# Layer-norm strips of the next stage: prepared inside the projection loop, or at the stage boundary from a bf16 copy

## What was changed

- `xscr`, the strip as loaded, goes from float32 to bf16. Its load moves from ScalarE's queue to GpSimd's, which converts on the way; the weight slabs are loaded by that queue as well, in the order of the program.
- `hoist_next` and the split into `prep_ln` and `prep_tr` go. One `prep_block` loads, normalizes and transposes a strip; it is called for all 8 strips of a stage at the stage's boundary.
- `xnscr`, the normalized strips, goes from 6 buffers to 2 and to another place in SBUF.
- The loads of K for the first two key/value heads of the attention wait in addition for the stores of V and Q and for the last transpose.
- The later stage's strip loads use semaphores dX instead of dY, and the Q projections all wait for the last copy into `xnT2`.

```diff
-    xscr = sb("xscr", [128, 2, D], F32, A1_OFF)
-    xnscr = sb("xnscr", [128, 6, D], BF16, A3_OFF + 8 * KB)
+    xscr = sb("xscr", [128, 2, D], BF16, A1_OFF)
+    xnscr = sb("xnscr", [128, 2, D], BF16, A1_OFF + 2 * D * 2)
...
-    def prep_ln(strip_src, pbi, is_first):
-        par = pbi % 2
-        sl = pbi % NXN
+    def prep_block(strip_src, par, xnT_slot, col0, is_first):
         war = [WAR.get(("xscr", par), ("vLN", 0))]
...
-        p.op("scalar", lambda s, strip_src=strip_src, par=par: s.dma_start(
+        p.op("gpsimd", lambda g, strip_src=strip_src, par=par: g.dma_start(
             xscr[:, par, :], strip_src), waits=war, inc=f"dX{par}", incn=16)
         dx = (f"dX{par}", p.v(f"dX{par}"))
         ar = ln_stats(xscr[:, par, :], par, first_waits=[dx])
-        nv = ln_norm(xnscr[:, sl, :], xscr[:, par, :], par, ar,
-                     extra=[WAR.get(("xnscr", sl), ("mTR", 0))])
+        nv = ln_norm(xnscr[:, par, :], xscr[:, par, :], par, ar,
+                     extra=[WAR.get(("xnscr", par), ("mTR", 0))])
         WAR[("xscr", par)] = ("vLN", nv)
-        return nv
-
-    def prep_tr(pbi, xnT_slot, col0, nv):
-        sl = pbi % NXN
         ev = transpose_strip(
-            xnscr[:, sl, :], IC,
+            xnscr[:, par, :], IC,
...
-    def hoist_next(si):
-        if si + 1 >= NSTG:
-            return
-        for k, (src, gi, col0) in enumerate(stages[si + 1]):
-            if k < NXN:
-                pbi = bases[si + 1] + k
-                nvs[pbi] = prep_ln(src, pbi, is_first=False)
-
-    for pair in range(NG1 // 2):
-        xn_ok = stage_boundary(pair)
-        hoist_next(pair)
+        for gi in range(2):
+            grp = 2 * pair + gi
+            evs = []
+            for j in range(GA1):
+                blk = grp * GA1 + j
+                evs.append(prep_block(xbt[blk], pb % 2, gi, j * 128,
+                                      is_first=(pair == 0 and gi == 0 and j == 0)))
+                pb += 1
+            xn_ok[gi] = ("vEV", evs[-1])
         for o in range(KVOC):
...
-    a2_ok = stage_boundary(NSTG - 1)
+    for gi in range(2):
+        for j in range(OWNG):
+            prep_block(xow[gi * OWNG + j], pb % 2, gi, j * 128, is_first=False)
+            pb += 1
+    a2_ok = ("vEV", p.v("vEV"))
...
+        if kv < 2:
+            kwaits += list(A1_V) + list(A2_Q) + [("mTR", A_TR_DONE)]
```

More of the change, by code:

```diff
@@ L184, in build @@
     pt = ctx.enter_context(nc.psum_tensor("pt", [128, 8, 128], BF16))
-    for s_ in ("dCst", "dX0", "dX1", "dY0", "dY1", "dW0", "dW1", "dW2",
+    for s_ in ("dCst", "dX0", "dX1", "dW0", "dW1", "dW2",
                "dSK0", "dSK1", "dSV0", "dSV1", "dSQ0", "dSQ1", "dSX0", "dSX1",
@@ L298, in build @@
     p.op("gpsimd", lambda g: g.dma_start(bsb, bcst), inc="dCst", incn=16)
-    NXN = 6
-    def prep_ln(strip_src, pbi, is_first):
-        par = pbi % 2
-        sl = pbi % NXN
+    def prep_block(strip_src, par, xnT_slot, col0, is_first):
         war = [WAR.get(("xscr", par), ("vLN", 0))]
@@ L323, in prep_tr @@
             dst_war=[WAR.get(("xnT", xnT_slot), ("mPE", 0))])
-        WAR[("xnscr", sl)] = ("mTR", p.v("mTR"))
+        WAR[("xnscr", par)] = ("mTR", p.v("mTR"))
         return ev
+    pb = 0
     assert NG1 % 2 == 0
-    stages = []
     for pair in range(NG1 // 2):
[L330 to L341, removed]
-        xn_ok = {}
[L343 to L349, removed]
-    def hoist_next(si):
-        if si + 1 >= NSTG:
-            return
-        for k, (src, gi, col0) in enumerate(stages[si + 1]):
-            if k < NXN:
-                pbi = bases[si + 1] + k
-                nvs[pbi] = prep_ln(src, pbi, is_first=False)
-    for pair in range(NG1 // 2):
-        xn_ok = stage_boundary(pair)
-        hoist_next(pair)
+        xn_ok = {}
+        for gi in range(2):
[7 more added lines that the diff above has]
+            xn_ok[gi] = ("vEV", evs[-1])
         for o in range(KVOC):
@@ L407, in build @@
             mm = proj_ochunk(bank, lambda i, gi=gi: xnT2[:, gi, i, 0:NA2T],
-                             halves, extra=[a2_ok[gi]], nw=NA2T)
+                             halves, extra=[a2_ok], nw=NA2T)
             par = (2 * o + gi) % 2
@@ L566, in build @@
         p.op("gpsimd", lambda g, tb=tb, par=par: g.dma_start(xstrip[:, par, :], xow[tb]),
-             waits=w0, inc=f"dY{par}", incn=16)
-        dx = (f"dY{par}", p.v(f"dY{par}"))
+             waits=w0, inc=f"dX{par}", incn=16)
+        dx = (f"dX{par}", p.v(f"dX{par}"))
         ar = ln_stats(ytm[:, tb, :], par, first_waits=[("vEV", C_EV)])
```

## The program it belongs to

```python
x = x + layernorm(attn(layernorm(x), w_qkv, w_dense))
x = x + layernorm(ffn(layernorm(x), w12, b12, w3, b3))
# attn: 32 query heads, 8 key/value heads of 128, causal; qkv = q @ w_qkv.T, then @ w_dense.T
# ffn:  silu(x1) * x2, [x1, x2] = x @ w12.T + b12, then @ w3.T + b3
# layernorm: (x - mean) / sqrt(var + 1e-5) over the 4096 features
```

## Where the time went without the edit

| | |
|---|---|
| time, median of 2 runs | 5362.23 us (5360.72 to 5363.74) |
| profiled execution, its own time | 5360.35 us |
| its span on the slowest core (core 2) | 5358.8 us |
| spans of the 8 cores | 5346.8 to 5358.8 us |
| mean granted TensorE clock, by core | 0.914 to 0.917 |
| TensorE matmul busy (PE) | 4187.3 us, 78% of the span |
| VectorE busy (DVE) | 1187.9 us, 22% |
| ScalarE busy (ACT) | 974.6 us, 18% |
| GpSimd busy (POOL) | 243.7 us, 5% |

### Profiler output for the unedited kernel

The page is one execution under the profiler, slowest core; times in us unless marked ns, Lnnn a source line. Parts: engine busy times, 40 slices in busy tenths (PEclk is TensorE's granted clock), DMA queues, the critical chain, the costliest instruction groups (busy, mean ns, idle before and its releaser), DMA issues.

```text
span 5358.8 us, 54892 instructions; the slowest of 8 cores (5346.8 to 5358.8 us)
## 1 busy us (share of the span) xinstructions
PE 4187.3 (78%) x20096; PEld 1903.8 (36%) x20096; DVE 1187.9 (22%) x1552; ACT 974.6 (18%) x1603; POOL 243.7 (5%) x463
## 2 busy tenths in 40 slices
PE   2595696684787998888888888871799999988880
PEld 1243243232333443333333333331344444433330
DVE  5403304205102000433333300017200000011116
ACT  0000000000000001888887600000000000000000
POOL 0000000000000000000000000000000000000000
PEclk9897897896997999999999999995899999999995
DMA  4443543444442445222222133333444444333335
GB/s 138 133 85 80 137 81 108 109 79 125 94 85 63 92 98 110 64 61 61 76 61 63 36 63 63 63 67 79 78 76 79 75 75 79 72 62 63 63 59 188
DMA packets 204508, 448.26 MB, mean 84 GB/s; under 512 B 79280, under 2 KB 136624, under 8 KB 194016
## 3 DMA queue, kind: packets, MB, share of 16 engines
q0 software_dynamic: 65760, 243.41, 26.5%
q1 hardware_dynamic: 132736, 117.46, 7.3%
q10 hardware_dynamic: 5760, 83.89, 4.3%
HBM read 637.65 MB, written 50.33 MB: 128 GB/s over the span
## 4 chain that ended last, share of the span: by engine, by line
PE 64%; DVE 13%; ACT 10%; DMA 6%; issue 5%; ACTq 0%; DVEq 0%; SPq 0%; POOL 0%; POOLq 0%
PE pp L281 55%; ACT psl L450 8%; DVE stats L218 5%; PE pt L248 5%; DMA xscr<-xb 3%; PE pp L498 2%; DVE xnT L253 2%; PE pp L504 1%; DMA xstrip<-X2DR 1%; DMA wsl<-wtape 1%; PE pp L442 1%; DVE psl L489 1%; DVE lntmp L514 1%; DVE ydst L632 1%; DMA xscr<-xown 1%
## 5 line engine op out<-in xcount | busy, mean ns | idle before, releaser
L281 PE MATMUL pp<-xnT,wsl 128*128 128x512 bf16 x6144 | 1355.2, 382 | 204.0 <-ACT kstage L371 195.0
L281 PEld LDWEIGHTS pp<-xnT,wsl 128*128 128x128 bf16 x6144 | 598.8, 98 | 936.8 <-issue 239.5
L281 PE MATMUL pp<-xn2T,wsl 128*128 128x512 bf16 x4096 | 887.0, 380 | 2.0 <-DMA wsl<-wtape 1.7
L450 ACT ACTIVATE psl<-pp,bsb 128x512 bf16<-128x512 f32 x1152 | 743.1, 687 | 197.0 <-PE pp L442 193.6
L281 PEld LDWEIGHTS pp<-xn2T,wsl 128*128 128x128 bf16 x4096 | 400.6, 98 | 488.0 <-issue 8.9
L498 PE MATMUL pp<-psl,vsl 128*128 128x512 bf16 x1152 | 442.1, 384 | 127.9 <-DVE psl L489 81.7
L281 PE MATMUL pp<-attn,wsl 128*128 128x512 bf16 x2048 | 454.2, 380 | 4.5 <-DVE attn L519 4.5
L204 POOL DMA_DIRECT2D wsl<-wtape x448 | 237.5, 530 | 4794.5 <-PE pp L281 4750.1
L281 PE MATMUL pp<-x,wsl 128*128 128x512 bf16 x2048 | 452.3, 379 | 1.4 <-DVE x L616 1.4
L504 PE MATMUL pp<-psl,onesb 128*128 128x512 bf16 x1152 | 442.7, 384 | 0.0
L442 PE MATMUL pp<-qsl,ksl 128*128 128x512 bf16 x1152 | 418.3, 381 | 16.5 <-DMA qsl<-QDR 16.5
(11 more groups left out here) (38 smaller groups left out, 1223.3 us busy)
## 6 DMA issues: line engine op xcount, KB each, us to landing
wsl<-wtape POOLq DMA_DIRECT2D x448, 512.0 KB, 5.6
xscr<-xb ACTq DMA_DIRECT2D x32, 2048.0 KB, 8.4
msl<-mtab SPq DMA_DIRECT2D x64, 512.0 KB, 3.5
xscr<-xown ACTq DMA_DIRECT2D x8, 2048.0 KB, 8.3
yout<-ostage SPq DMA_DIRECT2D x8, 2048.0 KB, 8.1
KDR<-kstage SPq DMA_DIRECT2D x64, 128.0 KB, 2.1
VDR<-vtstage SPq DMA_DIRECT2D x64, 128.0 KB, 4.3
QDR<-qstage SPq DMA_DIRECT2D x64, 128.0 KB, 4.6
```

The lines of the kernel that those rows point to most:

```text
L281: p.op("tensor", lambda t, i=i, bank=bank, hs=hs, rhs_fn=rhs_fn, nw=nw: t.matmul(pp[:, bank, 0:nw], wsl[:, hs, i % IC2, :], rhs_fn(i), sta ...
L450: p.op("scalar", lambda s, sbank=sbank, sl3=i % 3: s.activation(psl[:, sl3, :], pp[:, sbank, :], AF.Exp, bias=bsb[:, SHIFT_COL:SHIFT_COL + ...
```

## Expected

The prediction took TensorE's waits at five stage boundaries for VectorE's strips as the limit. Boundaries and stalls fall from 664 to 637 us, restarts and weight waits save 12, attention costs 4: 35 us less, 5327 us, range 5300 to 5352.

## Measured

The kernel now needs 0.74% less time.

| | before | after |
|---|---|---|
| median | 5367.71 us (10 runs) | 5324.57 us (11 runs) |
| lowest | 5358.47 us | 5319.65 us |
| span of the profiled execution, slowest core | 5358.8 us | 5322.2 us |
| projection matmuls (K, V, Q): idle before them | 204.0 us | 5.6 us |
| strip transposes: idle before them | 309.5 us | 474.7 us |

The ratio of the times is 0.9926, with a 95% interval of 0.9913 to 0.9939: 0.74% faster, or about 40 us (33 to 47 us, by the interval). Some executions of these kernels (seven of the 13 of the second experiment, its profiled one among them) ran at a lower granted clock and up to hundreds of microseconds longer; the medians count them, every ratio leaves them out.

What follows compares the result with a forecast made beforehand.

Steps and rivals of the forecast that it cites:

- stalls behind the hoisted strips: In the projection loop, TensorE's waits behind ScalarE's early strip work, 195 us in four stalls of 49 us, go.
- first boundary: Strip preparation ahead of the first stage's matmuls goes from 149 to 141 us, as normalization from bf16 is shorter.
- four later boundaries: Between stages, eight whole strips at 15.5 us replace two whole and six early ones: 80 to 124 us each.
- restarts, busy time of the projection matmuls: TensorE restarts at a low clock once a stage instead of twice, some 1.5 us in each stage.
- waits for weight slabs: In the projection loop, most of TensorE's 9 us of waits for weight slabs, beside the strip loads, should go.
- attention's first K load: At the start of attention, this load now waits for the last Q store of 6 us: 4 us back.
- strongest rival: Strip loads sharing the weight slabs' queue come late: 3 us for each of 40 strips, 120 us, time 5447 us.

Runs made afterwards that it cites:

- the second experiment: The kernel after the change, but with float32 strips, still loaded on GpSimd's queue without conversion; ratio to before 1.0012.

## Review

### Why the prediction was right

**The main cause.** The change took 195 us of waiting out of the projection loop and put about 180 us back at the boundaries. Before, ScalarE had the loads and standard deviations of six strips to do ahead of the first eviction of a K result, and TensorE, its four banks full, stood 49 us in each of four stages. With these six strips behind one K slab each instead of ahead of all, and nothing else changed, the waits for that eviction fell from 195.0 us to none and the kernel took 5204.68 us, 0.9709 of before. Without the early strips, each boundary has eight whole strips: between two stages' matmuls lie 125.4 us and not 80.2 us at the second stage, and over the four later boundaries the difference is 180 us. These two leave 15 us of gain; the smaller terms of the table add 16 us. Dropping the early strips is no gain by itself: with float32 strips loaded by ScalarE, as before, but none prepared early, the kernel took 5410.69 us, 1.009 of before. That the boundaries grew by less than the stalls gave back rests on the bf16 strips and on the other queue.

ScalarE's order was visible in the trace before: TensorE's projection matmuls had 195.0 us of idle time that ended with ScalarE's eviction of a K result (`ACT kstage`), in 4 waits, while ScalarE was busy 18% of the span. The Trainium skill ("PSUM — Partial Sum Buffer", section "Engine vs sequencer instructions") states that the queues of ScalarE, VectorE and GpSimd are strictly first in, first out; the run with the spread strips agrees, since only the place in the order was changed.

**The sum, term by term** (measured on the slowest cores, before core 2 and after core 1; and as the mean of all eight cores of each):

| term | predicted | slowest cores | mean of 8 |
|---|---|---|---|
| stalls behind the hoisted strips | -195 us | 195.0 to 0 | -194.7 us |
| first boundary | 149 to 141, -8 us | first matmul 149.5 to 140.2, -9.3 us | -10.1 us |
| four later boundaries | 80 to 124 each, +176 us | 322.0 to 502.0 together, +180.0 us | +178.5 us |
| restarts, busy time of the projection matmuls | -6 us | 1355.2 to 1350.2, -5.0 us | -8.2 us |
| waits for weight slabs | -6 us | 8.5 to 4.1, -4.4 us | -3.6 us |
| attention's first K load | +4 us | wait of its first matmul 16.5 to 19.2, +2.7 us | +3.3 us |
| sum | -35 us | -31 us | -35 us |

Each term was nearly right, and the small errors cancel. On the slowest cores attention starts 31.5 us earlier, which the sum explains; the two spans differ by 36.6 us (5358.8 less 5322.2), so that 5 us come from behind that point, and no row accounts for them. The core matters that much: on core 1 of both kernels the spans differ by 32.4 us (5354.6 less 5322.2), and in the mean of eight cores by 36.3 us. The interval of the ratio, 33 to 47 us less, holds the 35 us of the forecast; that the median of 5324.57 us lies only 2 us from the 5327 us forecast is luck. The prediction took each term from the stage where it acts, and not from the shares of busy time: VectorE was busy 22% of the span, and yet it set the length of every boundary.

**bf16 was worth the whole gain.** The prediction priced a whole strip at 16.55 us and took 1.07 us off it for a normalization of 1.35 us instead of 2.41 us. Over 40 strips that is 43 us, more than the 35 us that it forecast in all, and it did not say so. In the kernel with float32 strips, all else as in the change, the normalizations took 2412 ns, TensorE waited 43.2 us more for them (mean of eight cores), and the ratio to before was 1.0012 and not 0.9926: 46 us of the 5360. Without bf16 the change would have gained nothing. The statistics cost the same on either format (677 ns for 128 x 512 elements), so that only one of the strip's two large VectorE steps became shorter. The Trainium skill ("VectorE: DVE Perf Modes", section "The perf-mode tier table") lists tensor_scalar in SBUF at four times the base rate for bf16 and at twice for fp32, with 693 and 1227 ns for 2048 elements; the trace agrees, with 1346 ns from bf16 and 2412 ns from float32 for 4096 elements of each partition, about twice as long.

**The queue was worth as much, and the prediction treated it only as a risk.** It said that the two buffers give each load over 20 us, so that it hides, and put the strongest rival on loads that come late in the queue of the weight slabs. The loads did hide. What it left out is that on ScalarE's queue, the one used before, they would not all have done so. There, with float32 strips and no hoist, the first load of each later stage was issued only behind the last eviction and stood in the open, 10.2 us each, 40.8 us in all on the slowest core; the kernel took 5410.69 us, 1.009 of before. On GpSimd's queue the same load stands behind the issue of the last weight slab: in the kernel after, the first two strip loads of the second stage were issued at 368.8 us, 19 us ahead of the boundary at 388.0 us, and had landed when it began. With the float32 strips on GpSimd's queue and nothing else changed, the ratio was 1.0012. The parts are then: no hoist +48 us, the queue -42 us (1.009 to 1.0012), bf16 -46 us (1.0012 to 0.9926), 40 us less in all. Each part is uncertain by some 10 us, by the intervals, and the queue's holds only where nothing is prepared early.

The queue and the format are not free of each other. By the Trainium skill ("DMA: Bandwidth & Descriptors", section "SWDGE vs HWDGE vs iDMA") a cast during a DMA is to be had only on GpSimd's path; no run here tried it elsewhere. The cast hardly shortened the load: on the same queue the strips landed after a median of 8.7 us in bf16 and 9.1 us in float32 on the slowest cores, and the medians of the single cores go from 8.1 to 9.5 us and from 7.9 to 10.2 us.

**The strongest rival**, loads that come late in the shared queue, did not come about. In the kernel after, VectorE waited 16.3 us for strip loads, all at the start of the kernel.

**What stays open.** The 3 us before attention were read from two traces and not isolated. With the strips spread over the loop, 39 us of the 195 did not come back. In the mean of eight cores the waits for weight slabs grew by 36.4 us (6.1 to 42.5), which is nearly all of it. The saving for fewer restarts did not appear there: the projection matmuls were busy 1354.1 us in the mean (before 1353.1, with the change 1344.9), although the long stop in the middle of the stage was gone too. The granted clock was 0.98 in the stretch with strips and short waits (150 to 290 us), and 1.00 in one without (620 to 740 us). So the fall of the busy time by 5 to 8 us in the kernel after was read as the restarts' and was not isolated. That the slower landing of weights is due to the strip loads beside them follows from the DMA share (0.74 with them, 0.44 without) and was not tried by itself.

### What to carry to other kernels

Work that is moved ahead to hide it must also be short enough in the order of every engine that it passes through: ask what stands behind it in each engine's order, above all on the engine that empties PSUM, and place it piece by piece where the loop has slack (here that gave 156 us, where the whole change gave 40 us, and taking the early strips out by itself cost 48 us). When an early start is taken away, look for what it had been hiding, here a first load that the old queue issues only after the last eviction. Count what comes back to the boundary in the new form, not in the old: here a strip cost 15.5 us and not 16.55, and without that nothing would have been gained. Price each stage's boundary by its longest serial chain, a strip's time times the number of strips; an engine that is busy 22% of the span can still be the limit there.

### What the runs showed of the hardware that was not expected

- bn_stats takes 677 ns for 128 x 512 elements in float32 and in bf16 alike, while tensor_scalar on 128 x 4096 goes from 2412 ns to 1346 ns when its input goes from float32 to bf16.
- A load that converts from float32 to bf16 and writes half as much took about as long as the plain one on the same queue (medians of 8.7 and 9.1 us on the slowest cores, and the cores of one kernel differ by more); 8.1 us was the median on ScalarE's queue, with float32.
- The granted clock was 0.51 between 388 and 512 us of the kernel after, a boundary with transposes alone behind a stage of matmuls, and 0.98 between 512 and 640 us, with the matmuls; 0.51 is the lower of the engine's two levels (1.2 and 2.4 GHz). In the first 140 us, ahead of the first stage's matmuls, the record has 1.00 for as many transposes (254, against 252) and as much busy time (31.88 and 31.71 us). Yet the first 80 matmuls behind that boundary took 19.96 us, as slow as the 19.21 us behind the later one, where 80 take 17.6 us at the full clock (32 in 7.04 us). What sets the level, and whether the 1.00 was granted in fact, no run shows. The two stretches (us, length, busy us and count of PE, PEld, DVE, ACT and POOL, PEclk, DMA share, GB/s):

```profile
0.00:140.00 140.00, 31.88 (x254) 24.53 (x255) 73.27 (x111) 5.26 (x17) 7.78 (x18) 1.00 0.43 72
388.00:512.00 124.00, 31.71 (x252) 24.20 (x252) 73.14 (x112) 4.57 (x17) 4.76 (x9) 0.51 0.36 65
```
